# Expert gates by tanh about the logits' middle, and the last hidden chunk multiplied 128 columns wide

### Which function is being tuned?

```python
gate_logits = xf @ w_gate                               # tokens x 4
topk_logits, topk_idx = jax.lax.top_k(gate_logits, 2)
gates = jax.nn.softmax(topk_logits, axis=-1)
cw = jnp.sum(jax.nn.one_hot(topk_idx, 4) * gates[..., None], axis=1)
hmid = gelu(jnp.einsum('tc,ech->eth', xf, w1) + b1[:, None, :], approximate=True)
eo = jnp.einsum('eth,ehc->etc', hmid, w2) + b2[:, None, :]
moe = jnp.einsum('te,etc->tc', cw, eo)
return x + g_mlp[:, None, :] * moe
```

### What was edited?

The gates: the exponential less the largest logit, its mask, sum, reciprocal and product go. VectorE now subtracts the largest logit, ranks, and takes the mean of the two chosen logits with its sign turned; ScalarE takes the tanh about it; one VectorE instruction makes the gates. That last instruction is a step of its own (`gates`) in the scheduler, and the scheduler's table of lengths and of function tables is changed. The last chunk of the first matrix takes 128 columns of the weights, of which the last 64 are the neighbours' columns; the 64 rows of output that they make are not read.

```diff
-    "logits": (("PE", 0.77), ("DVE", 0.28), ("ACT", 0.2)), "route": (("DVE", 1.83),),
-    "fc1_last": (("PE", 0.38), ("ACT", 0.19)), ...
+    "logits": (("PE", 0.77), ("DVE", 0.12)), "route": (("DVE", 1.4), ("ACT", 0.2)), "gates": (("DVE", 0.1),),
+    "fc1_last": (("PE", 0.24), ("ACT", 0.19)), ...
...
-TABLES = {"exp": "exp", "share": "exp", "logits": "exp", "fc1_last": "gelu", "fc1_b": "gelu"}
+TABLES = {"exp": "exp", "share": "exp", "fc1_last": "gelu", "fc1_b": "gelu"}
...
-            tail = sb(f"tail{l}", [P, 3 * C + C + E * FF + more])
+            tail = sb(f"tail{l}", [P, 4 * C + E * FF + FC * P - FF])
...
-                        m = min(P, FF - c * P)
-                        o = ps[0:m, WIDE, c * P:(c + 1) * P] if c < FC - 1 else ps[0:m, ACTB, 0:P]
-                        last = two(o, w["w1"][:, e, c * P:c * P + m], w["w1_tail"][:, e, c * P:c * P + m],
-                                   hT[:, 1], hT_tail[:, 1])
+                        o = ps[:, WIDE, c * P:(c + 1) * P] if c < FC - 1 else ps[:, ACTB, 0:P]
+                        cols = slice(4 * C + e * FF + c * P, 4 * C + e * FF + (c + 1) * P)
+                        last = two(o, w["main"][:, cols], w["tail"][:, cols], hT[:, 1], hT_tail[:, 1])
...
-                if kind == "logits":
-                    act.wait_ge(top_ready, no(*step) + 1)
-                    act.activation(gex[:], lg[:], ACT.Exp, bias=neg_top[:]).then_inc(gate_exp, 1)
+                if kind == "route":
+                    act.wait_ge(middle_ready, no(*step) + 1)
+                    act.activation(leaning[:], lg[:], ACT.Tanh, bias=neg_middle[:]).then_inc(gates_tanh, 1)
...
-                    dve.tensor_reduce(neg_top[:], lg[:], AX.X, ALU.max, negate=True).then_inc(top_ready, 1)
                 if kind == "route":
+                    link(dve.tensor_reduce(top[:], lg[:], AX.X, ALU.max))
+                    link(dve.tensor_scalar(lg[:], lg[:], top[:], None, ALU.subtract))
...
-                    link(dve.tensor_scalar(rank[:], rank[:], 1.5, None, ALU.is_lt))
-                    dve.wait_ge(gate_exp, no(*step) + 1)
-                    link(dve.tensor_tensor(cw[:], gex[:], rank[:], ALU.mult))
-                    link(dve.tensor_reduce(gsum[:], cw[:], AX.X, ALU.add))
-                    link(dve.reciprocal(gsum[:], gsum[:]))
-                    link(dve.tensor_scalar(cw[:], cw[:], gsum[:], None, ALU.mult))
+                    link(dve.tensor_scalar(rank[:], rank[:], 1.5, 0.5, ALU.is_lt, ALU.mult))
+                    dve.tensor_tensor_reduce(twice[:], lg[:], rank[:], -1.0, 0.0, ALU.mult, ALU.add,
+                                             neg_middle[:]).then_inc(middle_ready, 1)
+                if kind == "gates":
+                    dve.wait_ge(gates_tanh, no(*step) + 1)
+                    link(dve.scalar_tensor_tensor(out=cw[:], in0=leaning[:], scalar=1.0, in1=rank[:],
+                                                  op0=ALU.add, op1=ALU.mult))
```

More of the change, by code:

```diff
@@ L143 @@
     "oT": (("PE", 0.45), ("ACT", 0.35)), "proj": (("PE", 0.56), ("DVE", 0.62)),
-    "logits": (("PE", 0.77), ("DVE", 0.28), ("ACT", 0.2)), "route": (("DVE", 1.83),),
-    "fc1_last": (("PE", 0.38), ("ACT", 0.19)), "fc1_a": (("PE", 0.9),), "fc1_b": (("PE", 0.9), ("ACT", 0.51)),
+    "logits": (("PE", 0.77), ("DVE", 0.12)), "route": (("DVE", 1.4), ("ACT", 0.2)), "gates": (("DVE", 0.1),),
+    "fc1_last": (("PE", 0.24), ("ACT", 0.19)), "fc1_a": (("PE", 0.9),), "fc1_b": (("PE", 0.9), ("ACT", 0.51)),
     "fc2_a": (("PE", 0.78),), "fc2": (("PE", 0.5), ("DVE", 0.26)), "add": (("DVE", 0.26),),
@@ L262, in chain_post @@
             put(("logits", l, t), w)
-            put(("route", l, t), last(("logits", l, t)))
+            put(("route", l, t), last(("logits", l, t)), following("gates", last(("gates", l, t))))
+            put(("gates", l, t), last(("route", l, t)))
         for e in range(experts(l)):
@@ L269, in chain_post @@
             put(("fc2_a", *s), last(("fc1_b", *s)), last(("fc1_last", *s)), following("fc2_a", (("fc2", *s), "PE")),
-                last(("route", l, t)) if l == MOE else None)
+                last(("gates", l, t)) if l == MOE else None)
             last_fc2 = put(("fc2", *s), (("fc2_a", *s), "PE"))
@@ L536, in build @@
         lg = sb("lg", [P, NE])
-        neg_top = sb("neg_top", [P, 1])
+        top = sb("top", [P, 1])
+        neg_middle = sb("neg_middle", [P, 1])
         above = sb("above", [P, NE, NE])
@@ L541, in build @@
         rank = sb("rank", [P, NE])
-        gex = sb("gex", [P, NE])
-        gsum = sb("gsum", [P, 1])
+        leaning = sb("leaning", [P, NE])
+        twice = sb("twice", [P, NE])
         cw = sb("cw", [P, NE])
@@ L595, in build @@
         var_ready, rstd_ready, x_normed, xT_psum = (sem(n) for n in ("var_ready", "rstd_ready", "x_normed", "xT_psum"))
-        logits_psum, top_ready, gate_exp = sem("logits_psum"), sem("top_ready"), sem("gate_exp")
+        logits_psum, middle_ready, gates_tanh = sem("logits_psum"), sem("middle_ready"), sem("gates_tanh")
         hid_psum = sem("hid_psum")
@@ L686, in load_qkv @@
             queue.dma_start(W[l]["qkv"], a[f"main{l}"][:, 0:3 * C]).then_inc(qkv_in[l], 16)
-            queue.dma_start(W[l]["tail"][0:TAIL], a[f"tail{l}"][0:TAIL]).then_inc(qkv_in[l], 16)
-            queue.dma_start(W[l]["tail"][ONE:ONE + 1], a[f"tail{l}"][ONE:ONE + 1]).then_inc(qkv_in[l], 16)
+            width = a[f"tail{l}"].shape[1]
+            queue.dma_start(W[l]["tail"][0:TAIL, 0:width], a[f"tail{l}"][0:TAIL]).then_inc(qkv_in[l], 16)
+            queue.dma_start(W[l]["tail"][ONE:ONE + 1, 0:width], a[f"tail{l}"][ONE:ONE + 1]).then_inc(qkv_in[l], 16)
         def load_piece(queue, l, n, pieces=2 * NT):
@@ L1224, in _ @@
                 if kind == "logits":
-                    n = no(*step)
-                    dve.wait_ge(logits_psum, n + 1)
+                    dve.wait_ge(logits_psum, no(*step) + 1)
                     from_bank(dve.tensor_copy(lg[:], ps[:, DVEB, 0:NE]), *step)
-                    dve.tensor_reduce(neg_top[:], lg[:], AX.X, ALU.max, negate=True).then_inc(top_ready, 1)
                 if kind == "route":
+                    link(dve.tensor_reduce(top[:], lg[:], AX.X, ALU.max))
+                    link(dve.tensor_scalar(lg[:], lg[:], top[:], None, ALU.subtract))
                     own = lg[:].unsqueeze(2).broadcast_to([P, NE, NE])
```

### What does the profiler show before the change?

How to read it: one execution, slowest core, us unless ns; L and a number is a source line. 1 busy time by engine, 2 the same in 40 slices (tenths; PEclk the granted TensorE clock), 3 DMA queues, 4 the chain that set the end, 5 groups by cost and what they waited for, 6 DMA issues and landing times.

```text
span 455.6 us, 11401 instructions; the slowest of 8 cores (449.1 to 455.6 us)
## 1 busy us (share of the span) xinstructions
PE 395.6 (87%) x4464; PEld 291.2 (64%) x4464; DVE 288.3 (63%) x886; ACT 280.9 (62%) x553; POOL 109.1 (24%) x127
## 2 busy tenths in 40 slices
PE   3689599999896799999897789999999998897875
PEld 3356476767674565676665565688578787685654
DVE  7367888777833698876744668964793333326641
ACT  1246377879673387787794277696778781524552
POOL 5053600117284590002112220000052020200200
PEclk9989899999999999999999989999999999898999
DMA  7500100002543722000714620000006020040000
GB/s 177 165 1 1 38 1 4 27 1 74 102 93 62 152 89 49 1 1 1 127 35 93 94 47 1 3 1 1 1 1 94 3 47 2 0 47 1 3 2 6
DMA packets 41503, 18.82 MB, mean 41 GB/s; under 512 B 38935, under 2 KB 40101, under 8 KB 41434
## 3 DMA queue, kind: packets, MB, share of 16 engines
q1 hardware_dynamic: 40202, 13.40, 15.9%
q0 software_dynamic: 1248, 4.69, 3.8%
HBM read 8.57 MB, written 0.07 MB: 19 GB/s over the span
## 4 chain that ended last, share of the span: by engine, by line
PE 57%; DVE 26%; ACT 8%; issue 5%; POOL 2%; DMA 1%; DVEq 0%; ACTq 0%; POOLq 0%; SPq 0%
DVE mx L1140 11%; PE ps L785 9%; PE ps L872 7%; PE ps L786 7%; PE ps L856 6%; PE ps L931 6%; PE ps L822 6%; PE ps L762 4%; PE ps L846 3%; PE ps L942 3%; PE ps L944 3%; ACT probs L964 2%; PE ps L781 1%; DVE q_parts L1154 1%; POOL hrstd L1343 1%
## 5 line engine op out<-in xcount | busy, mean ns | idle before, releaser
L1140 DVE TENSOR_REDUCE mx<-ps 128x1 f32<-128x512 f32 (+1 forms) x208 | 127.2, 643 | 34.2 <-PE ps L822 33.6
L964 ACT ACTIVATE probs<-ps 128x512 f32<-128x512 f32 x208 | 115.8, 595 | 18.2 <-PE ps L856 15.3
L822 PE MATMUL ps<-k_rows,q_rows 96*128 96x512 bf16 (+1 forms) x208 | 69.6, 376 | 8.4 <-DVE mx L1140 5.9
L1338 POOL TENSOR_TENSOR rstd<-var,half 128x1 f32<-128x1 f32 x29 | 16.1, 556 | 249.8 <-DVE var L1207 218.8
L872 PE MATMUL ps<-probs,v_unit 128*10 128x128 f32 x1664 | 58.2, 273 | 0.3 <-ACT probs L964 0.3
L785 PE MATMUL ps<-hT,main 128*128 128x128 f32 (+1 forms) x250 | 51.8, 289 | 2.0 <-ACT hT_tail L986 1.3
L856 PE MATMUL ps<-q_rows,k_rows 128*128 128x128 bf16 x576 | 48.5, 219 | 1.3 <-ACT probs L964 0.8
L786 PE MATMUL ps<-hT_tail,tail 128*128 128x128 f32 (+1 forms) x250 | 48.2, 275 | 0.0
L856 PEld LDWEIGHTS ps<-q_rows,k_rows 128*128 128x128 bf16 x576 | 37.6, 98 | 15.7 <-ACT probs L964 5.9
L872 PEld LDWEIGHTS ps<-probs,v_unit 128*10 128x10 f32 x1664 | 38.8, 91 | 11.8 <-issue 4.8
L1343 POOL TENSOR_TENSOR hrstd<-hvar,half 128x16 f32<-128x16 f32 x13 | 37.9, 2914 | 30.1 <-DVE hvar L1272 21.7
(11 more groups left out here) (182 smaller groups left out, 611.3 us busy)
## 6 DMA issues: line engine op xcount, KB each, us to landing
main<-in_main SPq DMA_DIRECT2D x2, 720.0 KB, 8.0
main<-in_main POOLq DMA_DIRECT2D x4, 333.5 KB, 3.4
main<-in_main POOLq DMA_DIRECT2D x4, 333.0 KB, 3.3
ada<-in_ada SPq DMA_DIRECT2D x6, 216.0 KB, 5.0
main<-in_main POOLq DMA_DIRECT2D x2, 360.0 KB, 3.7
main<-in_main SPq DMA_DIRECT2D x2, 216.0 KB
main<-in_main POOLq DMA_DIRECT2D x2, 216.0 KB, 3.5
ada<-in_ada POOLq DMA_DIRECT2D x2, 216.0 KB, 2.8
```

What stands on the lines that cost most here:

```text
L822: pe.matmul(bank[:, 0:width], q_rows[0:MROW, h, tile_cols(t)], keys[0:MROW, h, 0:width], start=True, stop=True).then_inc(max_psum, 1)
L964: act.activation(flat(probs[:, n % RING]), ps[:, KEYB + bank % 2], ACT.Exp).then_inc(key_read, 1)
L1140: dve.tensor_reduce(mx[:, t, part, step[3]:step[3] + 1], scores[:, 0:width], AX.X, ALU.max).then_inc(max_read, 1)
```

### How long did it take before?

| what | value |
|---|---|
| the profiled execution: its own time, its span on the slowest core | 457.67 us, 455.6 us |
| the 8 cores' spans, granted TensorE clock | 449.1 to 455.6 us, 0.980 to 0.989 |
| busy: PE, PEld, DVE, ACT, POOL | 87%, 64%, 63%, 62%, 24% |
| chain that ended last: PE, DVE, ACT, issue | 57%, 26%, 8%, 5% |
| hid<-ps 64x128 (GELU of the last chunk, L999) | 25 times, mean 270 ns |
| ACT_TABLE_LOAD: at L999, L964 and the rest | 14, 14 and 4 times, 1.28 us each |

### What did the forecast say?

TensorE was taken to bound layer 2's MLP, busy 114 of 122 us; 456.9 - 3.0 (chunk) - 0.5 (tables) = 453.4 us, with 453.2 us predicted, 447.5 to 458 us in 8 cases of 10.

### Faster or slower?

The edit cost 1.4% of the run time.

The changed kernel takes 462.39 us (median of 11 runs, 461.2 to 464.5); the kernel before, in 10 runs beside it, 456.20 us. The ratio is 1.0136, with a 95% interval of 1.0112 to 1.0159: slower by 1.4%. The forecast was 453.2 us.

The account below looks back on a forecast made before the run.

Parts of the forecast that it names:

- the new order: On all engines in all layers: changed lengths shift the scheduler's choices, put as a scatter of some 3 us either way.
- The wide chunk: Last chunk of the MLP's first matrix: 0.14 us saved 25 times, 3.5 us of TensorE, 3 us on the path.
- The tables: Layer 2, tile 3: if tanh shares the GELU's table, two 1.28 us loads and TensorE's 1.03 us wait go; even odds, 0.5 us.
- The gates' arrival: Layer 2's expert gates: some tenths of a us later, at no cost, since the first product needing them starts long after.
- The way to the other side: Layer 2: tanh and GELU share no table, two loads more in each of four tiles, 10.3 us of ScalarE; about 459 us.

### Why was the prediction wrong?

**The main cause.** The kernel's own scheduler orders all steps from a table of lengths, and the change shortened one entry, the matmuls of the MLP's last hidden chunk, from 0.38 to 0.24 us. The order that came of it made layer 1 longer: 106.0 to 115.8 us on cores of the same granted clock (0.989), although layer 1 has no expert gates. That is shown both ways: with this number alone changed in the kernel before, the kernel took 466.9 us (ratio 1.0244, 1.0201 to 1.0287); with this number alone put back in the changed kernel it took 451.3 us (0.9871, 0.9811 to 0.9930) and layer 1 was back at 105.7 us. What the bad order does can be seen at the end of layer 1: the last tile is stored 18.8 us after the one before it, against 11.9 us, and TensorE has little to run beside it but products that nobody reads, which the program puts where its plan foresees TensorE idle. Leaving these products out of layer 1 gave no time back (463.0 us), though at a lower granted clock (0.91 over layer 1, against 0.99).

The new entry was not the true length either. In the traces a chunk takes 0.58 us with 64 columns and 0.44 us with 128. The saving of 0.14 us is right, but it was taken off an entry that was already too low. Given 0.44 us, the changed kernel's plan orders layer 1 step for step as with 0.38 us, and plans 103.0 us for it, against 109.5 us with 0.24; that kernel was not run.

**The step that failed** is the new order, put in the forecast as "a scatter of some 3 us either way" around a gain of 3.5 us. It was a loss of 9.8 us in one layer. The rows that the forecast used came from layer 2 and from the modulation gates; nothing was read of the order in layer 1, where no instruction changed but the four chunks. An edit of the scheduler's input is an edit of every layer, and no row of the old trace can price an order that has not run. The scheduler's plan, which is computed before the program is built, has the sign, and the forecast does not use it: its last step starts at 425.9 us with the change, against 423.0 us before. The range, 447.5 to 458 us, was too narrow for that. Besides, the terms add up to 453.4 us; the 0.2 us down to the forecast's 453.2 us have no reason given.

**The wide chunk: right in size per chunk, wrong on the metric.** The last chunk was made 128 columns wide instead of 64. The forecast took 0.14 us for each of 25 chunks, and 3 us of the end. Per chunk it held: 0.58 us became 0.44 us for the same step, and the 0.17 us of issue behind the 64-column weights went. With nothing but the wide chunk changed in the kernel before, it gave 4.8 us between cores of clock 0.989 and 0.992, but 1.6 us of the kernel's time (0.9965, 0.9952 to 0.9979). The cores that set the time ran at a lower granted clock: the lowest was 0.960 to 0.968 in its runs, and 0.974 to 0.977 in those of the kernel before that the ratio uses. Why is open.

**The tables: a toss that came out well.** The forecast gave even odds that tanh shares the GELU's table. It does. In layer 2's last tile both loads of 1.28 us are gone: tanh runs at 397.79 between two GELUs, and TensorE's wait for the GELU fell from 1.03 to 0.24 us. What this was worth on the end of the changed kernel, 0.5 us by the forecast, was not measured by itself. On ScalarE's loads the Trainium skill ("ScalarE: Activation LUTs", section "Table sets: the hidden batching unit") lists tanh beside exp in one set; the trace agrees, with no load booked at the tanh of the modulation gates, and shows tanh served from the GELU's table too.

**The gates' arrival: wrong in "this costs nothing".** The forecast had the gates some tenths of a us later, and no cost in that. The gates are hardly later: counted from VectorE's copy of the logits, they are ready after 2.2 to 3.4 us before, and after 2.5 to 3.2 us with all changed instructions in the order of before. What is later is ScalarE's own step. The exponential could start 0.4 us after that copy starts, tanh only 2.0 us after it, behind the ranking. The forecast looked at who needs the gates (the first product scaled by them, 5 us later) and not at who stands behind tanh in ScalarE's queue. In the order of before, tanh waits 5.8 us in four tiles for VectorE's ranking, the GELUs behind it come late, TensorE waits 3.0 us for them, and layer 2 takes 153.6 us where the wide chunk alone has it at 149.3 us. In the changed kernel's own order 1.5 us of tanh's wait are left.

**The way to the other side: near in time, wrong in kind.** The forecast's strongest slower case was 459 us, by two more table loads in each tile of layer 2. Layer 2's stretch has 18 loads before and 18 after. The loads that were added stand in layer 1's, and come of the new order. Its rows before, on core 1, and after, on core 6 (the last of L966 already serves layer 2):

```profile
L964 ACT ACT_TABLE_LOAD x3 | 3.8, 1283 | 0.1
L999 ACT ACT_TABLE_LOAD x3 | 3.8, 1283 | 0.1
```

```profile
L966 ACT ACT_TABLE_LOAD x6 | 7.7, 1283 | 0.1
L1001 ACT ACT_TABLE_LOAD x4 | 5.1, 1283 | 0.1
L1005 ACT ACT_TABLE_LOAD x1 | 1.3, 1283 | 0.0
```

Five loads more, four of them for layer 1's own steps, are 6.4 us of ScalarE. How much of the 9.8 us they carry, and how much the tiles' new sequence, was not taken apart.

### What carries over to other kernels?

Where a kernel computes its order from a table of step lengths, an entry of that table is a change of the whole program: try it by itself, with no instruction changed, before it is bundled with a real saving, and try the saving in the old order. Look first at where the plan itself ends, which needs no run: here its last step came 4.6 us later when this one entry was made shorter. The plan is no measurement, as it showed nothing of the 5 us that the kernel gained with the entry put back. A list scheduler takes at each moment the most urgent step that is ready, so a shorter step can make a longer plan. And enter a length as the trace has it, not the old entry less the saving: here leaving the entry at 0.38 us was 11 us better than 0.24 us, while the trace has 0.44 us. And when an operand arrives later, look at what stands behind its reader in that engine's queue, not only at who needs the result.

### What did the runs show of the hardware?

- One table serves both tanh and the tanh-approximated GELU, and one serves tanh and exp: four tanh in layer 2 booked no load, three of them with the GELU's table loaded and one with the exponential's, and neither did those of layer 1's modulation gates, which run while the exponential's table is loaded. With the length put back to 0.38 us in the changed kernel, layer 2 took 147.1 us with 8 loads and ScalarE busy for 85.6 us, against 152.5 us, 18 loads and 99.0 us before.
- Here a table load cost ScalarE 1.28 us and hardly anything beside it. In tile 3 of layer 2 before, one ends at 394.46 and the exponential starts at 394.48, and the activation before it had ended at 393.17, 0.01 us ahead of the load. The Trainium skill ("ScalarE: Activation LUTs", section "What ACT_TABLE_LOAD costs") states the same 1283 ns for the load, and about 1380 ns of drain on top of it; the rows here show no such drain, and the measurement decides.

```profile
392.87 0.30 ACT L1022 ACTIVATE v_unit<-ps 128x144 f32<-128x144 f32 x1
...
394.48 0.30 ACT L994 ACTIVATE gex<-lg,neg_top 128x4 f32<-128x4 f32 x1
```

- Where TensorE stood idle instead of running the unread products, its granted clock over layer 1 fell to 0.91 on core 3 (0.50 from 257.1 to 259.3 us, the lower of the two levels, 1.2 instead of 2.4 GHz), from 0.99 with them on core 6 of the changed kernel.
- The last hidden chunk (fp32, two products, of 128 and of 17 rows of channels) held TensorE longer with 64 columns of weights than with 128: 0.58 us against 0.44 us, with 0.17 us of idle in front of the next weight load after the 64-column ones and none after the others.
